# ViT tower step: head halves, operand splitting on VectorE, fewer and other filler matmuls, earlier last outputs

## What was changed

The first step of the features is made in two halves of 512 columns, each with a DMA, a rounding, an argument and a sine of its own, and a first sine on a constant stands ahead of it, so that its table is loaded first. The high parts of queries and keys are copied by VectorE instead of ScalarE, right ahead of the low ones. The first batch's parts are spread in three groups of 24 copies instead of one set of 24 larger ones. In the second pass two filler matmuls of every middle batch go, and one step of ScalarE's rounding for the next features moves from group 4 to group 7. In the last batch filler matmuls are added between the half units and at group 7. At the end of the experts, the output of the last group but one is computed and leaves ahead of the last group's hidden layer, and the rows of batches 0 and 1 are loaded as soon as the groups that can hold them have been added.

```diff
@@ the second pass of the middle batches @@
-FILLED_SCORES = (1, 1)
-FILLS_H = 1
+TURNS_AT = 7
@@ VectorE @@
-            def rest(bt, g):
-                dve.wait_ge(high_in, 3 * bt + g + 1)
+            def parts(bt, g):
+                dve.wait_ge(raw_full, 3 * bt + g + 1)
                 if not is_first(bt):
                     dve.wait_ge(qk_spread[g], 16 * 24 * bt)
+                nc.vector.tensor_copy(high[:, g, :], raw[:, g % 2, :]).then_inc(high_in, 1)
+                dve.wait_ge(high_in, 3 * bt + g + 1)
                 nc.vector.tensor_tensor(low[:, g, :], raw[:, g % 2, :], high[:, g, :].bitcast(F32),
                                         ALU.subtract).then_inc(low_in, 1)
@@ ScalarE, in attention @@
                         if n % TILES == 0 and n > 0:
                             leave(n // TILES - 1)
-                            if nxt is not None and n == TILES:
-                                turns(nxt, 3)
-                        if bt is not None and n - 1 in QK_STEPS:
-                            high_part(bt, QK_STEPS[n - 1])
+                        if nxt is not None and n == TURNS_AT:
+                            turns(nxt, 3)
@@ TensorE, in group(n) @@
-                        if (n, s) == FILLED_SCORES and bt is not None:
-                            idle(1)
...
                         transposes(h, hraw, hT_full)
-                        if not is_first(i):
-                            pe.wait_ge(osb_in, i * QUADS)
-                        idle(FILLS_H)
@@ SyncE, the first batch's spreads @@
-            spread_all(0)
+            for g in range(QUADS):
+                spread_group(0, g)
@@ ScalarE, the start; VectorE has the like @@
+            nc.scalar.activation(ss[:, 0:1], nc.const_aps.tensor(1.0, [P, 1]), ACT.Sin)
             act.wait_ge(fband_in, 16)
-            turns(0, 0)
+            for c in range(2):
+                act.wait_ge((head_in, x_in[0])[c], 16)
+                nc.scalar.activation(feat[:, 0, c * SEQ:(c + 1) * SEQ].bitcast(I32), xt[:, c, :], ACT.Copy,
+                                     scale=fb[:, 0:1]).then_inc((head_turn, turn_in)[c], 1)
@@ TensorE, the last batch @@
                         scores(k, s, raw[:, s, :]).then_inc(third_full, 1)
+                        if x > 1:
+                            idle(1, psM)
...
+                        if n == FILLED_LAST:
+                            pe.wait_ge(mlate_in, LAST + 1)
+                            idle(1, psM)
...
+                    if n == FILLED_LAST:
+                        idle(2, psM)
@@ the experts' last pair, TensorE (m is the group) @@
+                if m == PG - 1 and not more:
+                    output(ep, m - 1)
                 hidden(ep, m)
+                if m == PG - 1 and not more:
+                    continue
@@ SyncE, the end @@
-    RUNS = ((0, 1), (1, 2), (2, 4), (4, 5), (5, 6), (6, 7), (7, 8))
+    RUNS = ((0, 2), (2, 3), (3, 4), (4, 5), (5, 6), (6, 7), (7, 8))
+    ENDED_WITH = tuple((b, NG + SEQ * (b + 1) // GS - 1) for b in range(2))
...
+        for b, m in ENDED_WITH:
+            sp.wait_ge(y_out[0], 32 * (NG * (E // 2 - 1) + m // 2 + 1))
+            sp.wait_ge(y_out[1], 32 * (NG * (E // 2 - 1) + m // 2))
+            sp.dma_start(f[:, b, :, :], sums[0:TOKENS, :].rearrange("(b t p) d -> b p t d", t=TILES, p=P)[b]).then_inc(got[b], 16)
```

More of the change, by code:

```diff
@@ L121 @@
 FILLED_FROM = 8
+FILLED_LAST = 7
 QTILES = TILES // 2
@@ L340, in tok_attention @@
         turn_in = sem("turn_in")
+        head_in, head_turn, head_arg, head_cosine, head_feat = [sem(f"head_{n}") for n in ("in", "turn", "arg", "cosine", "feat")]
         sine_arg, cosine_arg = sem("sine_arg"), sem("cosine_arg")
@@ L428, in sync @@
             chunks = ((0, 2), (2, 4), (4, 5))
+            sp.dma_start(xt[:, 0:1, :], x[0, :, 0:1, :]).then_inc(head_in, 16)
+            sp.dma_start(xt[:, 1:2, :], x[0, :, 1:2, :]).then_inc(x_in[0], 16)
             def piece(j):
@@ L434, in sync @@
                 a, b = chunks[c]
-                sp.dma_start(xt[:, a:b, :], x[0, :, a:b, :]).then_inc(x_in[c], 16)
+                if c:
+                    sp.dma_start(xt[:, a:b, :], x[0, :, a:b, :]).then_inc(x_in[c], 16)
                 for j in WORDER[4 * c:4 * c + 4]:
@@ L469, in spread_group @@
                                  src[first:first + HD, g, :].bitcast(F32)).then_inc(qk_spread[g], 16)
[L471 to L481, removed]
             def spread_maxima(i, x):
@@ L744, in attention @@
                     transposed(bt)
-                    rest(bt, 0)
+                    parts(bt, 0)
                 dve.wait_ge(mlate_full, i + 1)
@@ L748, in attention @@
                 if bt is not None:
-                    rest(bt, 1)
-                    rest(bt, 2)
+                    parts(bt, 1)
+                    parts(bt, 2)
                 normalise(i, 0)
@@ L974, in vector @@
             dve.wait_ge(fband_in, 16)
-            for e in range(STEPS):
+            for c in range(2):
+                cols = slice(c * SEQ, (c + 1) * SEQ)
+                dve.wait_ge((head_turn, turn_in)[c], 1)
+                nc.vector.scalar_tensor_tensor(out=feat[:, 0, cols], in0=xt[:, c, :], scalar=fb[:, 0:1],
+                                               in1=feat[:, 0, cols].bitcast(I32), op0=ALU.mult,
+                                               op1=ALU.subtract).then_inc((head_arg, sine_arg)[c], 1)
+                dve.wait_ge((head_arg, sine_arg)[c], 1)
+                nc.vector.tensor_scalar(feat[:, 1, cols].bitcast(I32), feat[:, 0, cols].bitcast(I32), 0x7FFFFFFF, None,
+                                        ALU.bitwise_and).then_inc((head_cosine, cosine_arg)[c], 1)
+            for e in range(1, STEPS):
                 angle(0, e)
@@ L1013, in vector @@
             for g in range(QUADS):
-                rest(0, g)
+                parts(0, g)
             fraction(1, 3)
@@ L1064, in squares @@
                 last.then_inc(ss_in, 1)
[L1066 to L1071, removed]
             def attention(i, bt, nxt):
@@ L1184, in scalar @@
             act.dma_start(cst[:, :], consts).then_inc(const_in, 16)
+            nc.scalar.activation(ss[:, 0:1], nc.const_aps.tensor(1.0, [P, 1]), ACT.Sin)
             act.wait_ge(fband_in, 16)
-            turns(0, 0)
+            for c in range(2):
+                act.wait_ge((head_in, x_in[0])[c], 16)
+                nc.scalar.activation(feat[:, 0, c * SEQ:(c + 1) * SEQ].bitcast(I32), xt[:, c, :], ACT.Copy,
+                                     scale=fb[:, 0:1]).then_inc((head_turn, turn_in)[c], 1)
             act.wait_ge(const_in, 16)
-            for e in range(STEPS):
+            for c in range(2):
+                act.wait_ge((head_cosine, cosine_arg)[c], 1)
+                cols = slice(c * SEQ, (c + 1) * SEQ)
+                nc.scalar.activation(feat[:, 0, cols], feat[:, 0, cols], ACT.Sin, scale=TWO_PI).then_inc((head_feat, feat_in)[c], 1)
+            turns(0, 1)
+            nc.scalar.activation(feat[:, 1, :], feat[:, 1, :], ACT.Sin, bias=HALF_PI, scale=-TWO_PI).then_inc(feat_in, 1)
+            for e in range(1, STEPS):
                 make(0, 1, e)
@@ L1197, in scalar @@
             make(1, None, 1)
-            for g in range(QUADS):
-                high_part(0, g)
             turns(1, 3)
@@ L1214, in embed @@
                 e, part = slot // 2, slot % 2
-                pe.wait_ge(feat_in, bt * SLOTS_F + slot + 1)
+                if slot or not is_first(bt):
+                    pe.wait_ge(feat_in, bt * SLOTS_F + slot + 1)
                 if slot == 0 and not is_first(bt):
@@ L1219, in embed @@
                     kt = 2 * a + part
+                    if is_first(bt) and slot == 0:
+                        pe.wait_ge((head_feat, feat_in)[m], 1)
                     if isinstance(bt, int) and bt == 0:
@@ L1226, in embed, with idle @@
                 last.then_inc(feat_free, 1)
-            def idle(count):
+            def idle(count, to=psO):
                 for _ in range(count):
-                    nc.tensor.matmul(psO[:, 0:D], ident, wp[:, 0, :], start=True, stop=True)
+                    nc.tensor.matmul(to[:, 0:D], ident, wp[:, 0, :], start=True, stop=True)
             def pair_free(i, u):
@@ L1539, in last_attention @@
                 pe.wait_ge(mrow_spread[0], 32 * BATCHES)
+                pe.wait_ge(mrow_in, LAST + 1)
                 for n in range(NPV):
@@ L1878, in sync @@
         pair(E // 2 - 1, False)
+        for b, m in ENDED_WITH:
+            sp.wait_ge(y_out[0], 32 * (NG * (E // 2 - 1) + m // 2 + 1))
+            sp.wait_ge(y_out[1], 32 * (NG * (E // 2 - 1) + m // 2))
+            sp.dma_start(f[:, b, :, :], sums[0:TOKENS, :].rearrange("(b t p) d -> b p t d", t=TILES, p=P)[b]).then_inc(got[b], 16)
         for s in range(2):
             sp.wait_ge(y_out[s], 32 * NG * E // 2)
-        for b in range(0, BATCHES, 2):
+        for b in range(2, BATCHES, 2):
```

(8 more changed lines are left out.)

## The computation

```python
xb = 2.0 * pi * xyz[..., None] * freq_bands                    # (8, 3, 512, 192, 6)
feat = concatenate([sin(xb), cos(xb)], -1).reshape(b, n, -1)   # 6912 features per token
h = einsum('bnf,of->bno', feat, W)                             # token embedding
h = layernorm(h + attention(h, w_qkv, b_qkv, w_proj, b_proj))  # softmax attention, 12 heads
# mixture of experts on all 4096 tokens, top 2 of 8, capacity 1280
z = 2.0 * buf; z = z * rsqrt(mean(z * z) + 1e-6) * norm_w
g, u = split(einsum('ecd,ehd->ech', z, w13))
y = buf + einsum('ech,edh->ecd', silu(g) * u, w2)
out = layernorm(h + (weights * y[of each token's picks]).sum(picks))
```

## Where the time went without the edit

| what | number |
|---|---|
| time, median of 3 (lowest to highest) | 1387.79 us (1386.31 to 1389.84) |
| the profiled execution | 1386.3 us, its span 1384.5 us |
| TensorE busy | 1314.3 us (95%) |
| VectorE / ScalarE / GpSimd busy | 924.3 / 798.7 / 291.4 us |
| first matmul of the embedding | at 10.45 us |
| first scores of a second pass in the middle | at 426.92 us, the next batch's embedding from 448.65 us |
| last indirect DMA to the tokens' rows | issued at 1355.56 us |
| VectorE's last statistics of the output norm | end at 1376.38 us |
| mean granted clock of TensorE | 0.978 of full speed |

### One profiled run, no edit

The page is one execution under the profiler, slowest core; times in us unless marked ns, Lnnn a source line. Parts: engine busy times, 40 slices in busy tenths (PEclk is TensorE's granted clock), DMA queues, the critical chain, the costliest instruction groups (busy, mean ns, idle before and its releaser), DMA issues.

```text
span 1384.5 us, 24505 instructions
## 1 busy us (share of the span) xinstructions
PE 1314.3 (95%) x8688; PEld 1106.5 (80%) x8688; DVE 924.3 (67%) x1623; ACT 798.7 (58%) x1199; POOL 291.4 (21%) x326
## 2 busy tenths in 40 slices
PE   6999999999999999999999999999979999999990
PEld 6998858885995788599579858955569999999990
DVE  7345656774885777488478747839856676677664
ACT  6644476457547645754764575443636666666653
POOL 0000000040021004002200400223163444443434
PEclk9999999999999999999999999999789999999995
DMA  7823002012101201110220111012116555545436
GB/s 272 225 34 54 18 21 51 20 48 49 47 10 60 50 22 46 48 47 6 62 51 23 46 46 35 4 40 62 59 47 195 116 117 122 114 79 104 64 42 193
DMA packets 84818, 95.11 MB, mean 69 GB/s; under 512 B 24061, under 2 KB 67765, under 8 KB 83722
## 3 DMA queue, kind: packets, MB, share of 16 engines
q1 hardware_dynamic: 66378, 76.20, 20.1%
q0 software_dynamic: 15584, 15.81, 7.2%
q10 hardware_dynamic: 2784, 2.18, 0.5%
HBM read 46.21 MB, written 28.85 MB: 54 GB/s over the span
## 4 chain that ended last, share of the span: by engine, by line
PE 85%; DVE 5%; ACT 4%; issue 2%; DMA 1%; SPq 1%; POOL 0%; POOLq 0%; ACTq 0%; DVEq 0%
PE tokacc L1223 41%; PE psG L1915 14%; PE side L1347 4%; PE pair L1316 4%; PE psY L1925 4%; PE pair L1362 3%; ACT pr L1099 2%; PE psY L1929 2%; PE tokacc L1289 2%; PE psT L1900 2%; PE pair L1250 2%; DVE mx L918 1%; PE pair L1304 1%; SPq L477 1%; PE side L1471 1%
## 5 line engine op out<-in xcount | busy, mean ns | idle before, releaser
L1223 PE MATMUL tokacc<-wk,early 128*128 128x192 f32 x3456 | 599.2, 331 | 10.5 <-ACT early L1045 10.5
L1223 PEld LDWEIGHTS tokacc<-wk,early 128*128 128x128 f32 x3456 | 562.7, 191 | 48.2 <-issue 36.6
L725 DVE TENSOR_REDUCE mx<-pair 128x2 f32<-128x1024 f32 x168 | 198.5, 1218 | 76.2 <-PE pair L1316 74.3
L1034 ACT ACTIVATE early<-early,fb 128x1024 int32<-128x1024 f32 x96 | 109.9, 1146 | 198.9 <-PE tokacc L1223 198.9
L1099 ACT ACTIVATE pr<-pair 128x1024 f32<-128x1024 f32 x168 | 162.0, 1044 | 51.4 <-PE pair L1362 51.3
L1915 PE MATMUL psG<-zz,w13h 128*128 128x256 f32 x960 | 168.8, 284 | 0.1
L2173 POOL DMA_INDIRECT token_sums<-ysb,zin x80 | 129.7, 1621 | 180.3 <-DVE ysb L2083 139.2
L534 DVE SCALAR_TENSOR_TENSOR early<-early,fb 128x1024 f32<-128x1024 f32 x96 | 122.8, 1279 | 29.8 <-ACT early L1034 28.3
L1915 PEld LDWEIGHTS psG<-zz,w13h 128*128 128x128 f32 x960 | 136.2, 189 | 0.3 <-issue 0.3
L1045 ACT ACTIVATE early<-early 128x1024 f32<-128x1024 f32 x112 | 113.6, 1014 | 27.6 <-DVE early L551 27.5
L1915 PE MATMUL psG<-zz,w13l 128*128 128x256 f32 x640 | 128.0, 282 | 0.0
(11 more groups left out here) (259 smaller groups left out, 1679.4 us busy)
## 6 DMA issues: line engine op xcount, KB each, us to landing
early<-in_x SPq DMA_DIRECT2D x16, 512.0 KB, 3.8
slot_rows<-pr SPq DMA_DIRECT2D x4, 1940.0 KB, 22.5
zin<-slot_rows SPq DMA_DIRECT2D x40, 194.0 KB, 2.5
early<-in_w SPq DMA_DIRECT2D x4, 1536.0 KB, 7.0
w13r<-in_w SPq DMA_DIRECT2D x4, 1536.0 KB, 7.2
wk<-in_wtok SPq DMA_DIRECT2D x9, 576.0 KB, 9.8
qx<-high SPq DMA_DIRECT2D x156, 32.0 KB, 2.0
kx<-high SPq DMA_DIRECT2D x156, 32.0 KB, 2.0
```

The lines of the kernel that those rows point to most:

```text
L725: nc.vector.tensor_reduce(mx[x][:, t, k:k + n + 1:n], p[:, :, :], AX.X, ALU.max, negate=True).then_inc(left[place(i, unit(i, ("a", u)))[0] ...
L1034: nc.scalar.activation(feat[:, a, :].bitcast(I32), xt[:, c:c + 2, :].rearrange("p c n -> p (c n)"), ACT.Copy, scale=fb[:, f:f + 1]).then_i ...
L1223: last = nc.tensor.matmul(tokacc[:, t, 0:D], feat[:, slot % RING_F, m * SEQ + t * P:m * SEQ + (t + 1) * P], wk[:, kt, :], start=(slot == 0 ...
```

## Forecast, written ahead of the run

The prediction took TensorE to bound the kernel almost everywhere, except ScalarE's exponentials in the middle of each second pass. Its terms, 17 + 3 + 2 + 4 + 2 = 28 us, gave 1360 us, range 1352 to 1370 us.

## On the chip

New time over old: 0.9919, so faster.

The changed kernel takes 1377.42 us (median of 4, 1375.86 to 1379.26) against 1387.47 us; the ratio is 0.9919, with a 95% interval of 0.9901 to 0.9937. That is 10 us faster, where about 28 were forecast, and lies outside the range of 1352 to 1370 us. The traced execution took 1377.8 us, its span is 1376.0 us. TensorE is busy 1311.6 us (95%), VectorE 941.8 us, ScalarE 787.0 us; the mean granted clock is 0.985.

What follows compares the result with a forecast made beforehand.

Steps and rivals of the forecast that it cites:

- The middle batches: Middle second passes: two fillers gone, 0.85 us, and ScalarE relieved, about 1.6 of 2.36 us; 2.4 us a batch, 17 in all.
- The seventh second pass: Second pass counted like the other six: 2.4 us gained, within the 17 us for seven batches.
- The last batch: Last attention: added fillers fit in waits for VectorE and partly hold the clock, 2 us gained, uncertain.
- The first batch's spreads: First batch: spreads start after the first low part, not the third, about 3 us earlier.
- The start: Kernel's start: one 1.28 us table load leaves the path, half steps come sooner, VectorE's clearing holds them; 2 us gained.
- The end: Kernel's end: two batches' statistics move ahead of the last load, 3 us; last indirect DMAs start about 1 us sooner.
- The other side: Middle second passes: without two fillers clock falls to 0.50, losing 5 us each, 35 in all; 1395 us; slower: chance 0.02.

## Looking back

### Why the prediction was wrong

**The main cause of the measured outcome.** The gain of 10 us (8.5 us between the two traces) is what four gains, about 15 us in the traces, leave after one loss of 6.2 us. Six middle batches give 6.0 us, the first batch's earlier spreads 4.5, the end 2.3 and the start 2.2. The loss is in the last batch, between the last embedding's copy and the experts' first transposes (128.2 us before, 134.4 after), and most of it is made by filler matmuls: without the 14 between the half units the kernel takes 1372.2 us instead of 1377.4 and this stretch 129.1 us; without any of the added ones the kernel takes 1370.7 us. Beside the 28 us forecast, two terms are far off: the middle second passes gave 11 us less than their 17, and the last batch lost 6 us where it should have gained 2.

**The middle batches: two gains, each well under its price.** I took the two removed fillers at their full 0.85 us on the chain and ScalarE's removed work (two copies of high parts and one rounding) at 1.6 of its 2.36 us, 2.4 us a batch, 17 us over seven. A batch went from 121.9 to 120.8 us, 1.0 to 1.1 us. The step that failed is to read a chain as if one engine led a whole stretch. Scores have two buffers; TensorE fills one as soon as ScalarE has emptied it and lays 1.6 us of projections and 1.0 us of weighing between. Before, ScalarE's rounding and high part ran just while TensorE made the projections of group 5 (440.53 to 442.05 us on ScalarE, 440.66 to 442.3 on TensorE). With them gone TensorE still makes the projections, and ScalarE waits 1.32 us for the scores behind them. Over the kernel its exponentials wait 62.1 us where they waited 51.4. With ScalarE's work put back alone a batch took 121.4 us, with the fillers put back alone 121.2 us: the work is worth 0.59 us (the high parts 0.47, the rounding 0.12) and the fillers 0.40, both well under their durations. Together that is 0.99 of the 1.07 us measured.

**The seventh second pass gave nothing.** I counted seven equal passes. In the seventh no embedding follows, and the last batch's first projection started 44.9 us after the embedding's copy before and 44.8 us after: the last exponentials start 28.6 and 28.5 us after the copy, and behind them the normalisation and the maxima on VectorE lead.

**The last batch: the sign was wrong.** I expected the added fillers to fit in waits for VectorE and to give 2 us by the clock. The step that failed is that they fit in waits: each of the 14 between the half units (scores for the row maxima, made for one head at a time) stands on TensorE's chain for 0.52 us, 7.3 us in all, and by the trace TensorE is busy without a break from 956 to 976 us. Before, VectorE's maxima led there (ten of them, 8.38 us on the chain) at full clock. The clock stood at 0.50 (1.2 GHz) only behind them, from 975.6 to 982.4 us; with the fillers it stays at 1.00 in the half units. Half of these 6.8 us, 3.4, is the most that a full clock could give back there, under half of what the fillers cost. Over the whole stretch to the experts the time at 0.50 fell from 27.3 to 17.1 us, which is worth 5.1 us at most, while all 18 added fillers take 9.8 us on the chain. By the Trainium skill ("TensorE: Matmul & The Clock Gate", section "A second HAM failure mode: psum-queue depth-cycling") short idle times between groups of matmuls let the clock swing between its two levels. The trace of the last batch agrees: TensorE was busy 4.61 of the 5 us from 972 to 977 us, in which the clock fell; the middle passes, with 0.76 us of waits in 11 us, kept it. With those 14 taken out again the clock fell for 3.4 us in the half units (a mean of 0.70 from 960 to 965 us) and the stretch to the experts went from 134.4 to 129.1 us. Whether the other four, at group 7 of the second pass and 2.5 us on the chain, cost or pay is not shown: without them too the kernel took 1370.7 us instead of 1372.2, and the runs of the two overlap.

**The first batch's spreads: the wait as forecast, the clock left out; 3 us expected, 4.5 to 5.2 measured.** With the one large set of copies put back alone the stretch between the first two copies of an embedding took 98.4 us against 93.3. The copies of the first four heads start two low parts sooner, 3 us, and their 16 us of issues end under the 15.6 us of the next embedding; the other two groups' copies are needed only later. Before, TensorE had been idle for 2.90 us ahead of the first scores, which is the term of the forecast. What the forecast put at nothing is the clock behind the wait: it stood at 0.50 for 3.4 us, and 32 matmuls of the embedding took 7.1 us instead of the 5.4 us of the changed kernel, another 1.7 us.

**The start: 2 us expected, 2.2 measured.** The first matmul comes at 8.53 instead of 10.45 us, and VectorE's clearing until 6.7 us holds it, as forecast. The traces show two table loads of 1.28 us before the first sine in the kernel before (at 4.55 and 8.05 us), and one, at 1.68 us, in the changed one, after which copies and sines both run. This fits the Trainium skill ("ScalarE: Activation LUTs", section "Table sets: the hidden batching unit"), which says that cheap functions such as copy stand in every table set.

**The end: 4 us expected, 2.3 measured.** The statistics of two batches did leave the path: from the first output statistics behind the last load to the end it takes 17.8 us (1358.21 to 1376.0) instead of 20.9. The step that failed is the other one: the last indirect DMA, expected 1 us sooner, started 0.9 us later, 21.4 us after the experts' last transposes instead of 20.5. With the output of the group before moved ahead, TensorE has nothing to do while silu, product and split of the last hidden chunk are made, and waits 1.8 us. Behind the last load ScalarE's 24 scalings, from 1359.84 to 1370.5 us without a break, are now the last engine work on the chain. These two readings are from the traces alone; no run took them apart.

**The other side did not occur.** The forecast's danger was a clock at half rate in every middle second pass. With the two middle fillers gone it stayed at full speed there, as it does with them put back.

### What to carry to other kernels

Where two engines hand buffers to each other in turn, price a removed piece by what the other engine does in the same microseconds: if it is busy on something that must come first, the piece was nearly free, and its removal shows up as idle time of the engine that was relieved. Price fillers for the clock before they go in: they can give back at most half of the time that TensorE's own work stands at half rate on the chain (half of 6.8 us here), and a filler between units that otherwise follow each other is paid (7.3 us here). A wait of TensorE can cost more than its length, since the work behind it may run at half rate (2.9 us of wait and 1.7 us of clock here). Moving work ahead to let a result leave early can uncover the latency which that work had been hiding; that is read from the traces alone.

### What the runs showed of the hardware that was not expected

In a middle second pass TensorE was busy 10.24 of 11 us by the trace, with 0.76 us of waits, and kept its full clock with the two fillers and without them (1.00 in both), while in the last batch of the kernel before, busy 4.61 of 5 us from 972 to 977 us, the clock's mean was 0.86 there and 0.50 from 977 to 982 us. The busy time in a profile alone did not tell the two apart. What does is left open.

In the first batch a single idle time of 2.90 us, in work that was otherwise dense, was followed by 3.4 us at a clock of 0.50; with the one large set of copies put back the same place showed 3.48 us of idle time and again 3.4 us at 0.50. Without the wait the clock stayed at 1.00.
